# Cross-attention and a routed expert layer: a copy buffer for the second slot row, and a new order around the dense expert steps

## What was changed

The second send reads a buffer `y_copy` which GpSimd fills with the rows and with the second label; the label is no longer rewritten by VectorE, and the next y rows wait for the copy and no longer for the second send. The first slot tile is turned between the last score steps. The step tables move one place up on VectorE. Around the first dense step (u = NU) the last two slot tiles are finished earlier. In the dense steps the remainder is formed on GpSimd, and the sums at the end are spread between the last dense steps.

`turn`, `turned_high` and `turned_low` (which turn a slot tile and split it) only move up in the source.

```diff
@@ -154,6 +154,7 @@
         w_tok = sb("w_tok", [P, 2, NE])
         acc = sb("acc", [P, NP, D])
         y_row = sb("y_row", [P, 2, WR])
+        y_copy = sb("y_copy", [P, WR])
         zero_row = sb("zero_row", [P, WR])
         held = [sb(f"held_{i}", [P, 1]) for i in range(3)]
 
...
@@ -473,11 +475,17 @@
                 if r == 0:
                     pool.wait_ge(slot_done, j + 1)
                     pool.wait_ge(zeroed, 16 * NE * min(j + 1, CAP // P))
+                    source = y_row[0:PW, j % 2, :]
                 else:
-                    pool.wait_ge(relabelled, j + 1)
+
+                    wait(pool, sent[1], 16 * j)
+                    pool.tensor_copy(y_copy[0:PW, 0:D], y_row[0:PW, j % 2, 0:D]).then_inc(copied, 1)
+                    pool.tensor_copy(y_copy[0:PW, D:D + 1].bitcast(i32), dest_i[0:PW, j, 1:2]).then_inc(copied, 1)
+                    pool.wait_ge(copied, 2 * j + 2)
+                    source = y_copy[0:PW, :]
                 wait(pool, sent[r], 16 * j)
                 pool.indirect_dma_start(slot_rows[:, :], bass.IndirectOffsetOnAxis(ap=slot_i[0:PW, j, r:r + 1], axis=0),
-                                        y_row[0:PW, j % 2, :], None).then_inc(sent[r], 16)
+                                        source, None).then_inc(sent[r], 16)
 
             def pair(i, first=False, late=False):
 
@@ -520,6 +528,10 @@
                     inv_std(1, NP - 1)
                 if u == 13:
                     inv_std(2, NP - 1)
+            for u in range(NU, UT):
+                pool.wait_ge(hhi_done, u + 1)
+                pool.tensor_tensor(h_lo[:, u % NB, :, 0:2 * PW], shown(h_sq, u), plain(h_hi[:, u % NB, :, 0:2 * PW]),
+                                   ALU.subtract).then_inc(hlo_done, 1)
 
             for b, (j0, j1) in enumerate(CB):
                 for r in range(2):
...
@@ -721,6 +744,8 @@
                     if first and q == 0:
                         pe.wait_ge(v_evac, 2)
                     scores(i, c + 1)
+                    if not more:
+                        turn(0)
                     scores(i, c + 2)
                     if more:
                         kv_part(n, 1, slot, 0, freed.get(q, ()))
...
@@ -836,20 +850,24 @@
 
             pe.wait_ge(welo_done, NW)
             pe.wait_ge(tab_done, 2)
-            turn(0)
+            turn(1)
             for d in range(GC, 0, -1):
                 pv(NP - 1, PC - d)
-            turn(1)
             pe.wait_ge(exp_done, B * NC)
             of = {}
             for u in range(UT):
                 of[u] = expert_of(u)
                 if u + 2 < NU:
                     turn(u + 2)
+                if u == NU:
+                    hidden_turn(u - 1)
+                    proj(u - 2, of[u - 2])
                 fc(u, of[u])
-                if 1 <= u <= NU:
+                if 1 <= u < NU:
                     hidden_turn(u - 1)
-                if u >= 2:
+                if u == NU:
+                    proj(u - 1, of[u - 1])
+                elif u >= 2 and u != NU + 1:
                     proj(u - 2, of[u - 2])
                 if u == step(7):
                     pe.wait_ge(ylo_done, NP)
...
@@ -942,6 +965,8 @@
                         x_transposed(i + 2)
                     if u == 10 and not first:
                         y_transposed(i - 1)
+                    if u == 11 and final:
+                        turned_high(0)
                     exps(i, 2 * u)
                     if half == 1:
                         exps(i, 2 * u + 1)
...
@@ -996,13 +1016,14 @@
                     act.wait_ge(sq_done, u + 1)
                     act.activation(h_hi[:, u % NB, :, 0:PW * 2], shown(h_sq, u), ACT.Copy).then_inc(hhi_done, 1)
 
-            turned_high(0)
             turned_high(1)
             for u in range(UT):
                 if u + 2 < NU:
                     turned_high(u + 2)
+                if u == NU:
+                    hidden_high(u - 1)
                 relu(u)
-                if 1 <= u <= NU:
+                if 1 <= u < NU:
                     hidden_high(u - 1)
                 if u >= NU:
                     hidden_high(u)
@@ -1143,20 +1164,14 @@
                 statistics(2, i, acc[:, i, :])
 
             def y_rows(i):
-                for r in range(2):
-                    wait(dve, sent[r], 16 * (i - 1))
+                wait(dve, sent[0], 16 * (i - 1))
+                wait(dve, copied, 2 * (i - 1))
                 if i < NS:
                     dve.tensor_copy(label(i), dest_i[0:PW, i, 0:1])
                 normalised(2, i, y_row[:, i % 2, 0:D], acc[:, i, :]).then_inc(y_done, 1)
 
             def label(i):
                 return y_row[0:PW, i % 2, D:D + 1].bitcast(i32)
-
-            def relabel(i):
-
-                for j in ranked(i):
-                    dve.wait_ge(sent[0], 16 * (j + 1))
-                    dve.tensor_copy(label(j), dest_i[0:PW, j, 1:2]).then_inc(relabelled, 1)
 
             def y_low(i):
                 dve.wait_ge(yhi_done, i + 1)
...
@@ -1345,12 +1364,12 @@
                     route_difference(0)
                 if u == 7 and final:
                     tiles_of_experts()
+                if u == 8 and final:
+                    tile_starts()
                 if u == 9 and final:
-                    tile_starts()
-                if u == 10 and final:
                     tile_table()
-                if u == 9:
-                    relabel(i)
+                if u == 11 and final:
+                    turned_low(0)
                 if u == 7:
                     if not first:
                         delta_statistics(i - 1)
...
@@ -1453,8 +1467,9 @@
             def beside_experts(at):
 
                 if at == 0:
+                    o_evac_step(NP - 1, 1)
+                if at == 4:
                     route_weights(0)
-                    o_evac_step(NP - 1, 1)
                 if at == 2:
                     inverse(NP - 1)
                 if at == 4:
@@ -1479,24 +1494,9 @@
                 if at == 18:
                     route_weights(1)
 
-            turned_low(0)
-            turned_low(1)
-            for u in range(UT):
-                if u + 2 < NU:
-                    turned_low(u + 2)
-                square(u)
-                if 1 <= u <= NU:
-                    hidden_low(u - 1)
-                if u >= NU:
-                    hidden_low(u)
-                if u >= 2:
-                    take(u - 2)
-                for at in (0, 2, 4, 7, 8, 9, 12, 15, 18):
-                    if step(at) == u:
-                        beside_experts(at)
-            take(UT - 2)
-            take(UT - 1)
-            for b, (j0, j1) in enumerate(CB):
+            def combine(b):
+
+                j0, j1 = CB[b]
                 for r, weight in enumerate((pr1, pr2)):
                     dve.wait_ge(expert_in[b][r], 16)
                     if r == 1:
@@ -1504,6 +1504,31 @@
                     for j in range(j0, j1 - 1):
                         dve.scalar_tensor_tensor(acc[0:PW, j, :], expert_out[0:PW, r, j, :], weight[0:PW, j:j + 1],
                                                  acc[0:PW, j, :], ALU.mult, ALU.add).then_inc(sum_done[0], 1)
+
+            turned_low(1)
+            for u in range(UT):
+                if u + 2 < NU:
+                    turned_low(u + 2)
+                if u == NU:
+                    hidden_low(u - 1)
+                    take(u - 2)
+                square(u)
+                if 1 <= u < NU:
+                    hidden_low(u - 1)
+                if u == NU:
+                    take(u - 1)
+                elif u >= 2 and u != NU + 1:
+                    take(u - 2)
+                if u == UT - 1:
+                    combine(0)
+                for at in (0, 2, 4, 7, 8, 9, 12, 15, 18):
+                    if step(at) == u:
+                        beside_experts(at)
+            take(UT - 2)
+            combine(1)
+            take(UT - 1)
+            combine(2)
+            combine(3)
 
 
 def kernel(x, ctx_2048, mask_BxS2_ik0, g_xattn, g_ffn, L0_xattn_Wq, L0_xattn_bq, L0_xattn_Wk, L0_xattn_bk,
```

More of the change, by code:

```diff
@@ L306, in gated_cross_attention_moe @@
         dest_done = sem("dest_done")
-        relabelled = sem("relabelled")
+        copied = sem("copied")
         diff_done = sem("diff_done")
@@ L452, in _ @@
             pool.memset(y_row[:, :, :], 0.0).then_inc(ones_done, 1)
-            pool.wait_ge(ones_done, 5)
+            pool.memset(y_copy[:, :], 0.0).then_inc(ones_done, 1)
+            pool.wait_ge(ones_done, 6)
             def inv_std(ln, i):
@@ L674, in router, with turn @@
                     .then_inc(lg_done, 1)
+            def turn(u):
+                pe.wait_ge(rows_in[u % RR], 16 * (u // RR + 1))
+                if u == 0:
+                    pe.wait_ge(v_evac, NP * UN)
+                wait(pe, yslo_done, u)
+                for h in range(SH):
+                    for k in range(KD):
```

(19 more changed lines are left out.)

## The computation

```python
x = x + tanh(g_xattn[0]) * xattn(layernorm(x), ctx_2048, mask, Wq, bq, Wk, bk, Wv, bv, Wo, bo, gamma, beta, residual_scale)
x = x + tanh(g_ffn[0]) * ffn(layernorm(x), w_router, w_fc, w_proj)

def ffn(x, w_router, w_fc, w_proj):
    top_vals, top_idx = top_k(x_flat @ w_router, 2)
    probs = softmax(top_vals)
    w_tok = zeros((N, 8)).at[rows, top_idx].add(probs)
    h = square(relu(einsum('nc,ecd->ned', x_flat, w_fc)))
    y = einsum('ned,edc->nec', h, w_proj)
    return einsum('nec,ne->nc', y, w_tok)
```

## The kernel as it stood

| | |
|---|---|
| time, median of three runs | 1258.14 us (1255.47 to 1264.72) |
| the profiled execution | 1266.1 us |
| its span | 1264.3 us |
| TensorE matmul busy | 1152.3 us, 91% |
| VectorE / ScalarE / GpSimd busy | 68% / 53% / 12% |
| mean granted TensorE clock | 0.958 |
| chain that ended last: TensorE / issue / VectorE / DMA / GpSimd | 46% / 27% / 11% / 8% / 5% |
| in it: DMA slot_rows<-y_row,slot_i | 7% |
| in it: DVE acc L1505 (sums at the end) | 1% |

### One profiled run, no edit

How to read it: one execution, slowest core, us unless ns; L and a number is a source line. 1 busy time by engine, 2 the same in 40 slices (tenths; PEclk the granted TensorE clock), 3 DMA queues, 4 the chain that set the end, 5 groups by cost and what they waited for, 6 DMA issues and landing times.

```text
span 1264.3 us, 55985 instructions
## 1 busy us (share of the span) xinstructions
PE 1152.3 (91%) x24824; PEld 1103.8 (87%) x24824; DVE 861.4 (68%) x2017; ACT 664.5 (53%) x846; POOL 146.0 (12%) x157
## 2 busy tenths in 40 slices
PE   4899999989989898989989898989999898988884
PEld 4899999989989898989979898989999897977774
DVE  4567676766757575766757676766777576766676
ACT  2466565645555454645545464645565454644432
POOL 0000000010101001010101101010101001022431
PEclk9899999999989898998989899999999898999988
DMA  5122222221222232232223232221232122104305
GB/s 161 55 81 82 80 83 81 82 89 55 79 75 76 79 87 63 82 88 55 79 59 86 83 85 65 83 88 55 79 89 69 51 61 71 45 25 117 101 32 160
DMA packets 59489, 98.58 MB, mean 78 GB/s; under 512 B 14515, under 2 KB 42035, under 8 KB 59251
## 3 DMA queue, kind: packets, MB, share of 16 engines
q1 hardware_dynamic: 49538, 79.55, 22.6%
q10 hardware_dynamic: 6832, 8.92, 2.0%
q0 software_dynamic: 2880, 6.53, 1.4%
HBM read 70.32 MB, written 24.71 MB: 75 GB/s over the span
## 4 chain that ended last, share of the span: by engine, by line
PE 46%; issue 27%; DVE 11%; DMA 8%; POOL 5%; SPq 1%; ACT 1%; DVEq 0%; POOLq 0%; ACTq 0%
PE v_ps L593 13%; PE k_ps L596 12%; PE sc_ps L619 10%; DMA slot_rows<-y_row,slot_i 7%; PE o_ps L634 6%; POOL rstd L458 2%; DVE prob L1273 2%; DVE vst L1065 1%; POOL slot_rows L479 1%; DVE kl L1050 1%; PE sc_ps L536 1%; PE sc_ps L537 1%; PE sc_ps L538 1%; DVE acc L1505 1%; POOL xr L463 1%
## 5 line engine op out<-in xcount | busy, mean ns | idle before, releaser
L888 ACT ACTIVATE prob<-sc_ps,m_bias 125x896 f32<-125x896 f32 x384 | 377.8, 1009 | 347.4 <-PE sc_ps L619 346.9
L593 PE MATMUL v_ps<-wv_hi,c_hi 64*125 64x256 f32 x1520 | 320.0, 291 | 2.7 <-DVE c_lo L1056 2.6
L596 PE MATMUL k_ps<-c_hi,wk_hi 64*128 64x500 f32 x760 | 314.5, 414 | 0.0
L593 PE MATMUL v_ps<-wv_lo,c_hi 64*125 64x256 f32 x1520 | 308.5, 283 | 0.0
L593 PE MATMUL v_ps<-wv_hi,c_lo 64*125 64x256 f32 x1520 | 307.8, 283 | 0.0
L596 PE MATMUL k_ps<-c_lo,wk_hi 64*128 64x500 f32 x760 | 300.6, 396 | 0.0
L596 PE MATMUL k_ps<-c_hi,wk_lo 64*128 64x500 f32 x760 | 299.1, 393 | 0.0
L1065 DVE TENSOR_TENSOR vst<-v_ps,rowv 125x512 f32<-125x512 f32 x191 | 131.2, 687 | 206.7 <-PE v_ps L593 206.7
L593 PEld LDWEIGHTS v_ps<-wv_hi,c_hi 64*125 64x125 f32 x1520 | 234.2, 190 | 17.7 <-issue 5.7
L1273 DVE TENSOR_SCALAR prob<-prob 125x896 f32<-125x896 f32 x384 | 232.9, 619 | 21.3 <-ACT prob L888 20.7
L619 PE MATMUL sc_ps<-q_hi,kh 64*125 64x224 f32 x1536 | 235.9, 272 | 7.2 <-ACT prob L888 7.2
(11 more groups left out here) (190 smaller groups left out, 1663.1 us busy)
## 6 DMA issues: line engine op xcount, KB each, us to landing
raw<-in_ctxT SPq DMA_DIRECT2D x96, 500.0 KB, 3.8
slot_rows<-zero_row SPq DMA_DIRECT2D x112, 132.0 KB, 3.8
rows<-slot_rows SPq DMA_DIRECT2D x32, 132.0 KB, 2.3
w_raw<-in_we ACTq DMA_DIRECT2D x16, 256.0 KB, 4.5
rec<-inv_scratch SPq DMA_DIRECT2D x64, 56.0 KB, 2.1
expert_out<-expert_rows SPq DMA_DIRECT2D x6, 448.0 KB, 8.7
xq<-in_x ACTq DMA_DIRECT2D x16, 112.0 KB, 3.9
xr<-in_x ACTq DMA_DIRECT2D x16, 112.0 KB, 3.8
```

What stands on the lines that cost most here:

```text
L593: v_last = pe.matmul(v_ps[0:TC, j * D:(j + 1) * D], c_s[v_rows, cs], w_m[v_rows, k, :], start=begin and j == 0, stop=end, skip_group_check ...
L596: k_last = pe.matmul(k_ps[:, half, 0:TG], w[k_rows, k, ws], c_m[k_rows, :], start=begin, stop=end)
L888: act.activation(prob[0:TC, c % PB, :].rearrange("p (c n) -> p c n", c=2), sc_ps[0:TC, 2 * (c % 2):2 * (c % 2) + 2, 0:NH * S // 2], ACT.Ex ...
```

## Timing with the edit

Run time went down by 4.3%.

| | before | after |
|---|---|---|
| time, median of four runs each | 1260.21 us (1255.47 to 1264.72) | 1205.58 us (1204.66 to 1206.65) |
| span of the profiled execution | 1264.3 us | 1202.9 us |
| mean granted TensorE clock | 0.958 | 0.982 |
| TensorE / VectorE / GpSimd busy | 91% / 68% / 12% | 94% / 72% / 14% |

The ratio is 0.957, with a 95% interval of 0.953 to 0.961: 54.6 us between the medians, 61.4 us between the two traces (the profiled execution of before took 1266.1 us, above its median). The median of before is 1260.21 here and was 1258.14 ahead, as a fourth run of 1262.28 us has come.

What follows compares the result with a forecast made beforehand. The prediction took TensorE to bound the attention stage, with a gap once a pair while VectorE waited for the second send. It summed 1258 - 77 + 3 - 2 = 1182 us, range 1168 to 1208.

Steps and rivals of the forecast that it cites:

- The way to the other side: Attention pairs: GpSimd copies slowed beside VectorE, gaps stay, handover loss stays, 1263 us; chances 0.03 within 1%, 0.02 slower.
- 47 of idle time: Attention, from the fourth pair: nearly all of VectorE's 48.2 us of waits for the second send goes, counted as 47 us.
- 30 of the clock: TensorE behind 12 attention gaps: most of 33 us lost at granted clock 0.68 comes back, counted as 30 us.
- The handover: Attention to experts: first slot rows again near 1138, two score steps now behind their turn; 3 us of loss allowed.
- The dense steps and the end: Dense steps and the sums at the end of the kernel: counted together as a gain of 2 us.
- The base: Whole kernel before the change: 1258 us, the time from which the forecast subtracted its gains.

## Review

### Why the prediction came out as it did

**The main cause.** The prediction said that TensorE's gap once a pair came from VectorE waiting for the second send to land before it wrote the next y rows, and that a copy ahead of the send would end it. That is what happened. With the wait put back, and all else of the change in place, the kernel took 1282.8 us and not 1205.6; with the copy buffer alone, without all the rest, it took 1201.8 us. In one pair the GpSimd copies were through at 995.66 and VectorE came to the y rows at 997.32, 1.7 us later; in no pair did it wait for them. The way to the other side that the prediction named, copies slowed beside VectorE until nothing is won, showed itself only in small: beside VectorE's pass over `prob` the two copies took 0.45 and 0.57 us, and at 1062.09, without that pass beside them, 0.39 and 0.18.

**The size of the gain, two terms near the mark and one cost unseen.** 77 us were counted, 47 of idle time and 30 of the clock; in the traces it is 68.4 us, of which 63.4 lie in the twelve gaps and 5.0 in the last pair. Here is TensorE around one gap, before and after (start us, us, line, in brackets the idle time ahead):

```profile
1054.06 1.88 PE L634 MATMUL o_ps<-prob,vst 125*17 125x56 f32 x128
1061.36 0.61 PE L664 MATMUL k_ps<-cst,y_row 112*128 112x112 f32 x2 [5.42 <-DVE y_row L1044]
...
1072.54 1.77 PE L634 MATMUL o_ps<-prob,vst 125*17 125x56 f32 x128
```

```profile
995.19 1.07 PE L646 MATMUL o_ps<-prob,vst 125*17 125x56 f32 x71
996.51 0.29 PE L646 MATMUL o_ps<-prob,vst 125*17 125x56 f32 x4 [0.25 <-issue]
997.26 0.89 PE L646 MATMUL o_ps<-prob,vst 125*17 125x56 f32 x53 [0.45 <-issue]
998.08 0.41 PE L676 MATMUL k_ps<-cst,y_row 112*128 112x112 f32 x2
...
1006.81 1.77 PE L646 MATMUL o_ps<-prob,vst 125*17 125x56 f32 x128
```

- Idle time: TensorE's waits for the y rows in the twelve pairs, 49.8 us, are all gone; 47 was counted.
- Clock: from the turn of the y rows (`k_ps<-cst,y_row`) to the next products of `pv` (`o_ps<-prob,vst`) it took 11.18 us in this pair and takes 8.73; over the twelve pairs 129.6 and 104.1, so 25.5 us, and 30 was counted. The prediction read 2.75 us behind one gap and multiplied by 12; the mean is 2.1. The gaps were not alike: near 921 us in the trace of before the y rows waited only 0.54 us for the send, the clock stayed at 1.00 from there to the next gap, and the same work took 8.73 us. With the gaps of before filled by products that nobody reads, the clock stayed at 1.00 throughout and the twelve stretches took 104.5 us, so the term is the clock's, though that kernel as a whole was no faster (1260.1 us against 1261.3).
- The unseen cost: the 128 products of `pv` (the probabilities with the values) ahead of the turn, in one piece before, now run in three, with two short waits for "issue" (for nothing that the profile shows) between them. From first to last they take 2.96 us and not 1.88; over the twelve pairs 35.5 and not 22.5, so 13.0 us. The prediction had no such term. They are as long with the buffer alone (35.5 us) and with the wait for the send put back (35.4), and shorter with the gaps filled (28.8). What breaks them up stays open.

49.8 + 25.5 - 13.0 makes 62.3 of the 63.4 us. That the two gap terms sum to 75.3, so near the 77, is in part luck: one was too small and the other too large.

The Trainium skill, on "TensorE: Matmul & The Clock Gate" (Part 1: The HAM clock gate), says of the array's clock that "the default state is throttled, and activity releases the throttle". This case's traces agree: the granted clock stood at half, 1.2 of 2.4 GHz, behind an idle gap of before (0.50 from 1061.40 to 1065.00 us), and at full (1.00 from 270 to 1053.80) when the same gaps were filled.

**The handover, 3 us allowed, 6.2 us lost.** From the y rows of the last pair but one to the first product of the experts it takes 16.8 us and took 10.6. The prediction had seen that the last second copies still go one after the other. It missed two things. The y rows of this pair come 68.4 us earlier, but the slot rows only 65.1, which makes 3.3 us. With the buffer alone those y rows were written 1.8 us later and the slot rows were turned at the same time (1073.00), so that much of the y rows' gain is of no use here. And TensorE now sits 7.79 us ahead of the slot rows, where it sat 0.93, and pays for it again, as it did behind most of the gaps. Busy time from the turn of the first slot tile to the first product of the experts, before and after (PEclk is the third number from the end):

```profile
1138.15:1141.82 3.67, 2.64 (x134) 2.18 (x135) 1.48 (x3) 1.00 (x4) 0.00 (x0) 1.00 0.50 139
```

```profile
1073.07:1079.65 6.58, 5.99 (x158) 5.01 (x159) 2.01 (x4) 2.78 (x5) 0.00 (x0) 0.70 0.50 126
```

These 2.9 us are the rest of the loss, at a clock of 0.70 and not 1.00. The two score steps behind the early turn, for which the 3 us stood, cost less: with that turn put back behind them it took 5.27 us from the turn to that product (at 0.67), 1.3 less, and the kernel 1203.3 us. The other 1.6 us are about what the low clock costs: 0.33 of 5.27 us makes an estimate of 1.7. The prediction had counted a clock loss behind the gaps and none here.

**The dense steps and the end, a gain of 2 us forecast, a loss of 0.8 measured.** From the first product of the experts to the last matmul it takes 106.5 us (1079.65 to 1186.14), 107.9 before and 106.3 with the buffer alone; from there to the end 16.8 us, 14.6 before and 14.6 with the buffer alone. Two timelines of after show one reason, GpSimd's remainder and VectorE's squares of the dense steps:

```profile
1166.09 1.14 POOL L533 TENSOR_TENSOR h_lo<-h_sq,h_hi 128x448 fp32r<-128x448 f32 x1
1168.46 1.15 POOL L533 TENSOR_TENSOR h_lo<-h_sq,h_hi 128x448 fp32r<-128x448 f32 x1 [1.24 <-ACT h_hi L1017]
```

```profile
1163.35 0.62 DVE L1448 TENSOR_TENSOR h_sq<-h_relu 128x448 f32<-128x448 f32 x1 [1.49 <-ACT h_relu L1008]
...
1165.41 2.30 DVE L1448 TENSOR_TENSOR h_sq<-h_relu 128x448 f32<-128x448 f32 x1 [1.10 <-ACT h_relu L1008]
1168.85 1.24 DVE L1448 TENSOR_TENSOR h_sq<-h_relu 128x448 f32<-128x448 f32 x1 [1.14 <-ACT h_relu L1008]
```

A square takes 0.62 us where GpSimd is free, and 2.30 and 1.24 us beside a remainder; with the buffer alone, the remainder on VectorE, none took more than 0.63 us. Both squares shown end 0.48 us behind the end of the remainder beside them (1167.71 and 1167.23, 1170.09 and 1169.61). The eight squares of the dense steps take 8.8 us, 5.0 with the buffer alone, so VectorE gives back 3.7 of the 5.0 us of remainders that it was spared. The Trainium skill, on the "GPSIMD Engine Reference" (1. Specifications), has GpSimd's way to the on-chip memory shared with VectorE, with contention for VectorE instructions that have two inputs there; the square has two, and the rows agree. The sums then put their own wait ahead of the last takes:

```profile
1183.75 5.33 DVE L1505 SCALAR_TENSOR_TENSOR acc<-expert_out,pr,acc 112x256 f32<-112x256 f32 x6
1189.00 0.86 DVE L1462 SCALAR_TENSOR_TENSOR acc<-sc_ps,w_tok,acc 112x256 f32<-112x256 f32 x2
...
1193.37 0.87 DVE L1462 SCALAR_TENSOR_TENSOR acc<-sc_ps,w_tok,acc 112x256 f32<-112x256 f32 x2
1194.39 3.64 DVE L1505 SCALAR_TENSOR_TENSOR acc<-expert_out,pr,acc 112x256 f32<-112x256 f32 x8
```

The first six sums take 5.33 us, while 20 of them take 10.18 us with the buffer alone, 0.51 each. The last take is done at 1194.24, 8.1 us behind the last matmul, where it was 0.9 us before. The dense rows are stored first, so all five stores go out between 1194.27 and 1198.37, and the last lands 4.9 us after the last sum, 3.3 before. Which part of these 2 us is whose was not tried.

**The base.** The rows were read from an execution of 1266.1 us and taken off a median of 1258.1. In the traces the whole change is worth 61.4 us, between the medians 54.6.

So the direction and the cause were right, and the range held the time (1205.6, within 1168 to 1208) only near its end. Of the 24 us between forecast and time, 8.6 are the gain that was counted too large (77 and 68.4), for which the broken `pv` products alone, 13.0 us, are more than enough; 3.2 are the handover, 2.8 the end, 8.0 the base, and the rest is the median against the profiled run of after.

### What to carry to other kernels

Where a buffer is held until a transfer has landed, and the engine that refills it feeds TensorE, a copy of 1 us on an idle engine can free it; look for the engine that pays twice, by the gap and by the slower clock behind it. Size a repeated gap by its total in the waits and by the stretches behind all of its repeats, not by one sample times a count; look in the trace of the changed kernel for waits that are new, as they can take back a part (13.0 of 75.3 us here); and subtract from the execution that the rows come from. Work moved to an idle engine isn't free if both engines then work from the same memory at once, and work put earlier into a queue makes what stands behind it wait for its inputs.

### What the runs showed of the hardware

- TensorE's program was the same before and with the buffer alone, yet 24 waits for "issue" of together 8.4 us appeared in the runs of 128 products of `pv`, and those took 13.0 us longer. All five changed kernels have such waits (8.3 to 8.5 us), with and without the gaps, with and without the copies. What sets them was not tried and stays open.
- The copy of a single column on GpSimd took 0.57 us or a little more in 13 of 14 cases, longer than the copy of 256 columns ahead of it (0.45), and 0.18 us in one. In 12 of the 13 VectorE's pass over `prob` ran beside it, in the other `c_lo` for most of it; in the one (1062.44) neither did. So by these rows the duration goes with what VectorE does beside it.
- An indirect send of 112 rows of 1056 bytes landed after 2.6 us at the least and 6.1 us in the median in the kernel before, where most of the sends went beside loads of the context: 2.6 us at the last sends, with the DMA engines busy 9% to 16%, and 6.8 us at 1053.84, with 52%. The Trainium skill, on "DMA: Bandwidth & Descriptors" (Anatomy of one DMA — SWDGE (gpsimd) path), puts a transfer at a fixed part of about 2.0 us plus its bytes at 436 GB/s; for 118 KB that makes an estimate of 2.3 us, near the quickest sends of this case and far from the median.
